# Two transformer blocks on eight cores: layouts of loads, place of gate rows, order of work around the first attention

### What does this kernel compute?

```python
mod = silu(c) @ ada_w + ada_b            # shift, scale, gate for attention and for the feed-forward
h = (layer_norm(x)) * (1 + sc_msa) + sh_msa
x = x + g_msa * (attention(h, 16 heads of 9) @ wo + wo_b)
h = (layer_norm(x)) * (1 + sc_mlp) + sh_mlp
block 0: x = x + g_mlp * (gelu(h @ fc1_w + fc1_b) @ fc2_w + fc2_b)        # 144 -> 576 -> 144
block 1: 4 experts 144 -> 576 -> 144, the two with the highest gate logits weighted by their softmax
         x = x + g_mlp * sum_e cw[e] * (gelu(h @ w1[e] + b1[e]) @ w2[e] + b2[e])
```

### What does the change do?

Host-side layouts make `x`, the projection weights and `w2` contiguous for a partition, `x` comes in one load behind the constants, the condition row rides with the constants, and block 1's projection weights are loaded separately, later. The gate rows are made inside the loop instead of before it. GpSimd splits the second head group half by half ahead of the loop's maxima, and does its fills of tails and masks at the start. Behind the loop the order on VectorE and TensorE is changed and `keep_warm` products are put between the stages. GpSimd waits for each gate product before the next.

```diff
-CB_BANK, GATE_BANK = 5, (3, 2)
+CB_BANK, GATE_BANK = 5, (6, 4)
...
 NPROB = 3
-KQ_SLOT = {2: 2, 3: 3, 6: 4, 7: 5, 9: 6, 10: 7}
+KQ_SLOT = {2: 2, 3: 3, 5: 4, 6: 5, 8: 6, 9: 7}
...
         def _(sp):
-            sp.dma_start(X[:, 0:TU, :], x[0:SU, :].rearrange("(c p) d -> p c d", p=P)).then_inc(s["x_in0"], 16)
-            sp.dma_start(X[:, TU:T, :], x[SU:S, :].rearrange("(c p) d -> p c d", p=P)).then_inc(s["x_in1"], 16)
             sp.dma_start(cst[:, :], consts).then_inc(s["consts_in"], 16)
+            sp.dma_start(X[:, :, :].rearrange("p t d -> p (t d)"), x).then_inc(s["x_in"], 16)
             sp.dma_start(ada_c0, ada_cols[:, 0:NMOD, :]).then_inc(s["ada0_in"], 16)
-            sp.dma_start(wq_m[:, :, :], wqkv.rearrange("l p f -> p l f")).then_inc(s["wq_in"], 16)
+            sp.dma_start(wq_m[:, 0, :], wqkv[:, 0, :]).then_inc(s["wq_in"], 16)
...
             sp.dma_start(ada_gt[0:KT_, :], ada_gates[P:D + 1, :]).then_inc(s["adag_in"], 16)
-            sp.dma_start(w_tail[0:RG, 3 * D:], w_tails[:, 3 * D:]).then_inc(s["wt1_in"], 16)
-            sp.dma_start(wo_m[:, :, :], wo.rearrange("l p f -> p l f")).then_inc(s["wo_in"], 16)
-            sp.dma_start(wo_t[:, :, :], wo_tails.rearrange("l p f -> p l f")).then_inc(s["wo_in"], 16)
-            sp.dma_start(w2_0[:, 0:NM0 - 1, :], w2[0:(NM0 - 1) * P, :].rearrange("(m p) d -> p m d", p=P)).then_inc(s["w2_in"], 16)
-            sp.dma_start(w2_0[0:R0 + 1, NM0 - 1, :], w2[(NM0 - 1) * P:HID + 1, :]).then_inc(s["w2_in"], 16)
+            sp.dma_start(wo_m[:, :, :], wo).then_inc(s["wo_in"], 16)
+            sp.dma_start(wo_t[:, :, :], wo_tails).then_inc(s["wo_in"], 16)
+            sp.dma_start(w2_0[:, 0:NM0 - 1, :], w2_a).then_inc(s["w2_in"], 16)
+            sp.dma_start(w2_0[0:R0 + 1, NM0 - 1, :], w2_last).then_inc(s["w2_in"], 16)
...
             sp.dma_start(w_rest[:, W_GATE:], w_parts[:, W_GATE:]).then_inc(s["wt2_in"], 16)
-            sp.dma_start(w2_1[:, :, :], w2[HID + 1:, :].rearrange("(m p) d -> p m d", p=P)).then_inc(s["w2e_in"], 16)
+            sp.dma_start(wq_m[:, 1, :], wqkv[:, 1, :]).then_inc(s["wq1_in"], 16)
+            sp.dma_start(w_tail[0:RG, 3 * D:], w_tails[:, 3 * D:]).then_inc(s["wt1_in"], 16)
+            sp.dma_start(w2_1[:, :, :], w2_e).then_inc(s["w2e_in"], 16)
...
+                if i:
+                    pool.wait_ge(s["gated"], i)
...
-            pool.wait_ge(s["qk_ev"], T)
-            pool.wait_ge(a0["spv"], U * NSPLIT)
-            g1, g2, g3 = [(pool, a0["spp"], NSPLIT * (hg - 1), hg, range(T), range(T), sp_p) for hg in range(1, NHG)]
-            split_begin(*g1)
-            split_middle(*g1)
-            max_parts(0)
-            split_end(*g1)
-            pool.wait_ge(a0["spp"], NSPLIT)
-            max_parts(1)
-            split_begin(*g2)
-            max_parts(2)
-            split_middle(*g2)
-            max_parts(3)
-            split_end(*g2)
-            pool.wait_ge(a0["spp"], 2 * NSPLIT)
-            max_parts(4)
-            split_begin(*g3)
-            max_parts(5)
-            split_middle(*g3)
-            max_parts(6)
-            split_end(*g3)
-            pool.wait_ge(a0["spp"], 3 * NSPLIT)
-            for k in range(7, NSLOT):
-                max_parts(k)
-                if k >= 8:
-                    weights(k - 8)
-            at = NSLOT - 8
-            pool.wait_ge(s["w_split"], at - GATED0)
...
                 pool.memset(below[:, e, 0:e], 1.0).then_inc(s["below_p"], 1)
+            for u in range(U):
+                pool.wait_ge(s["qk_ev"], TU * (u + 1))
+                pool.wait_ge(a0["spv"], NSPLIT * (u + 1))
+                ts = norm_tiles(0, u)
+                split_group(pool, a0["spp"], NSPLIT * u, 1, ts, ts, sp_p)
+                pool.wait_ge(a0["spp"], NSPLIT * (u + 1))
+            g2, g3 = [(pool, a0["spp"], NSPLIT * hg, hg, range(T), range(T), sp_p) for hg in range(2, NHG)]
+            max_parts(0)
+            split_begin(*g2)
+            max_parts(1)
+            split_middle(*g2)
+            max_parts(2)
+            split_end(*g2)
+            pool.wait_ge(a0["spp"], 3 * NSPLIT)
+            max_parts(3)
+            split_begin(*g3)
+            max_parts(4)
+            split_middle(*g3)
+            max_parts(5)
+            split_end(*g3)
+            pool.wait_ge(a0["spp"], 4 * NSPLIT)
+            max_parts(6)
+            for k in range(7, NSLOT):
+                max_parts(k)
+                weights(k - 7)
+            at = NSLOT - 7
...
             pool.wait_ge(s["zero_q"], zq)
-            for i in range(at, at + 10):
+            for i in range(at, at + 12):
...
             rstd_of(2, 0)
-            for i in range(at + 10, at + 15):
+            for i in range(at + 12, at + 19):
...
                 pool.wait_ge(a1["spp"], NSPLIT * (hg - NHV[1] + 1))
-            for i in range(at + 15, GATED + N_SPLIT):
+            for i in range(at + 19, GATED + N_SPLIT):
...
         def _(act):
-            act.dma_start(c_row[:, :], cond.partition_broadcast(P)).then_inc(s["cond_in"], 16)
...
             preload(ACT.Silu, 1)
-            act.wait_ge(s["cond_in"], 16)
-            act.activation(silu_row[:, 0:D], c_row[:, :], ACT.Silu).then_inc(s["silu_a"], 1)
+            act.wait_ge(s["consts_in"], 16)
+            act.activation(silu_row[:, 0:D], c_row, ACT.Silu).then_inc(s["silu_a"], 1)
             preload(ACT.Exp, 2)
+            def gates_out(n):
+                cs = (slice(0, 3), slice(3, 4))[n]
+                act.wait_ge(s["gate_mm"], n + 1)
+                act.activation(gates[:, cs, :].rearrange("p g d -> p (g d)"), ps[:, GATE_BANK[n], 0:(cs.stop - cs.start) * D],
+                               ACT.Copy).then_inc(s["gates_a"], 1)
+            def kq_out0(n):
+                act.wait_ge(a0["kq_tr"], n + 1)
+                act.activation(kqT[:, n, :, :].rearrange("p k c -> p (k c)"), psb[KQ0_BANK[n]], ACT.Copy).then_inc(a0["kq_ev"], 1)
             modulate(0, 0)
-            for t in range(TU):
-                qk_out(0, t)
             modulate(0, 1)
-            for t in range(TU, T):
+            for t in range(T):
...
                 values_out(0, t)
-            for n, cs in enumerate((slice(0, 3), slice(3, 4))):
-                act.wait_ge(s["gate_mm"], n + 1)
-                act.activation(gates[:, cs, :].rearrange("p g d -> p (g d)"), ps[:, GATE_BANK[n], 0:(cs.stop - cs.start) * D],
-                               ACT.Copy).then_inc(s["gates_a"], 1)
-            def kq_out0(n):
-                act.wait_ge(a0["kq_tr"], n + 1)
-                act.activation(kqT[:, n, :, :].rearrange("p k c -> p (k c)"), psb[KQ0_BANK[n]], ACT.Copy).then_inc(a0["kq_ev"], 1)
-            for n in range(1, 4):
-                kq_out0(n)
+            kq_out0(1)
+            kq_out0(2)
+            kq_out0(3)
+            gates_out(0)
+            gates_out(1)
+            kq_out0(4)
...
+            outputs0(4)
             stats(1, 0)
-            outputs0(4)
...
             last_heads_out(1, 4)
+            residual_proj(1)
+            stats(1, 1)
...
             tile_sums(2, 0)
-            residual_proj(1)
-            stats(1, 1)
+            normalise(1, 1)
+            normalise_parts(1, 1)
...
             variances(2, 0)
-            normalise(1, 1)
-            normalise_parts(1, 1)
+            modulated_parts(1, 1)
             normalise(2, 0)
-            modulated_parts(1, 1)
...
-            def gate_rows(n):
+            def gate_main(n):
+                pe.wait_ge(a0["kq_ev"], n + 1)
+                pe.wait_ge(s["cb_v"], 2)
+                pe.wait_ge(s["adag_in"], 32)
                 cs = (slice(0, 3 * D), slice(3 * D, 4 * D))[n]
-                to = ps[:, GATE_BANK[n], 0:cs.stop - cs.start]
-                mm(to, cb_m[:, :], ada_g[:, cs], start=True, stop=False)
-                mm(to, cb_t[:, :], ada_gt[0:KT_, cs], start=False, stop=True).then_inc(s["gate_mm"], 1)
+                mm(ps[:, GATE_BANK[n], 0:cs.stop - cs.start], cb_m[:, :], ada_g[:, cs], start=True, stop=False)
+            def gate_tail(n):
+                cs = (slice(0, 3 * D), slice(3 * D, 4 * D))[n]
+                mm(ps[:, GATE_BANK[n], 0:cs.stop - cs.start], cb_t[:, :], ada_gt[0:KT_, cs], start=False, stop=True).then_inc(s["gate_mm"], 1)
...
             transpose_main(0, 1)
-            keep_warm(3, 4)
...
             project_tails(0, 0)
+            project_values(0)
...
             pe.wait_ge(s["cb_v"], 2)
-            project_values(0)
             project_values(1)
-            pe.wait_ge(s["qk_ev"], T)
-            pe.wait_ge(s["adag_in"], 32)
-            gate_rows(0)
-            gate_rows(1)
...
                 else:
-                    pe.wait_ge(a0["spp"], NSPLIT * hg)
+                    pe.wait_ge(a0["spp"], NSPLIT * (hg + 1))
...
                     pe.wait_ge(a0["kq_ev"], n)
-                if k == 1:
-                    pe.wait_ge(s["gates_a"], 2)
...
                     pe.wait_ge(a0["kq_ev"], 3)
+                    pe.wait_ge(s["gates_a"], 2)
...
```

(79 more changed lines are left out.)

### What did one profiled run look like?

How to read it: one execution, slowest core, us unless ns; L and a number is a source line. 1 busy time by engine, 2 the same in 40 slices (tenths; PEclk the granted TensorE clock), 3 DMA queues, 4 the chain that set the end, 5 groups by cost and what they waited for, 6 DMA issues and landing times.

```text
span 181.6 us, 3953 instructions; the slowest of 8 cores (176.9 to 181.6 us)
## 1 busy us (share of the span) xinstructions
PE 136.2 (75%) x1083; PEld 77.5 (43%) x1083; DVE 113.9 (63%) x307; ACT 81.6 (45%) x159; POOL 78.9 (43%) x201
## 2 busy tenths in 40 slices
PE   6638794876698988768999479839873059778994
PEld 2225562442333333423546355625442035443993
DVE  0075336687459999893834686355799998623552
ACT  3211342449858889672770014312577016561230
POOL 7150042887427766487760171010988930001200
PEclk9975999559879999996999978975999558999999
DMA  4864994511100111110000000700000000000000
GB/s 44 181 213 110 301 219 116 169 37 24 25 15 20 22 30 22 27 22 9 4 0 4 0 2 2 260 0 0 4 0 2 0 0 4 0 4 2 0 4 18
DMA packets 10813, 8.68 MB, mean 48 GB/s; under 512 B 5415, under 2 KB 9802, under 8 KB 10561
## 3 DMA queue, kind: packets, MB, share of 16 engines
q1 hardware_dynamic: 10647, 8.35, 17.5%
q10 hardware_dynamic: 144, 0.07, 0.9%
HBM read 7.29 MB, written 0.07 MB: 41 GB/s over the span
## 4 chain that ended last, share of the span: by engine, by line
PE 50%; DVE 18%; issue 13%; ACT 8%; DMA 5%; POOL 4%; DVEq 1%; ACTq 0%; POOLq 0%
PE ps L1114 7%; DVE qk L860 5%; DMA X<-in_x 5%; PE ps L1161 4%; PE ps L1096 4%; DVE nmx L785 4%; PE ps L990 3%; PE ps L1393 3%; ACT arena L546 3%; PE ps L999 3%; PE ps L1076 2%; PE ps L1362 2%; PE ps L1177 2%; PE ps L1287 2%; PE ps L1278 2%
## 5 line engine op out<-in xcount | busy, mean ns | idle before, releaser
L785 DVE TENSOR_REDUCE nmx<-ps 128x2 f32<-128x1024 f32 x32 | 38.3, 1219 | 9.3 <-PE ps L1076 9.0
L546 ACT ACTIVATE arena<-ps 128x512 f32<-128x512 f32 x64 | 34.8, 597 | 12.9 <-PE ps L1096 10.8
L319 POOL TENSOR_TENSOR rstd<-ve,minus_half 128x2 f32<-128x2 f32 (+1 forms) x7 | 4.9, 696 | 43.4 <-DVE ve L643 43.4
L1114 PE MATMUL ps<-arena,vS 128*32 128x256 f32 x256 | 19.4, 430 | 2.2 <-DVE o_tok L753 1.7
L962 PE MATMUL ps<-warm 128*128 128x512 bf16 x46 | 15.7, 490 | 1.6 <-DVE warm L720 1.6
L1076 PE MATMUL ps<-kqT 64*128 64x512 bf16 x64 | 14.0, 426 | 3.7 <-DVE nmx L785 3.1
L1096 PE MATMUL ps<-qmT,kqT 64*128 64x256 bf16 x128 | 13.7, 287 | 4.1 <-ACT arena L546 3.9
L490 ACT ACTIVATE hT<-ps,ab_b,ab_a 128x256 f32<-128x256 f32 (+1 forms) x6 | 3.3, 546 | 29.2 <-PE ps L970 13.9
L604 ACT ACTIVATE arena<-ps 128x1024 f32<-128x1024 f32 x8 | 8.1, 1024 | 13.5 <-PE ps L1287 13.5
L970 PE MATMUL ps<-cst,z 128*128 128x128 f32 x13 | 4.4, 360 | 11.8 <-DVE z L661 11.8
L389 POOL CAST qk<-nmx 128x2 bf16<-128x2 f32 x32 | 6.1, 192 | 15.4 <-DVE nmx L785 14.6
(11 more groups left out here) (188 smaller groups left out, 299.2 us busy)
## 6 DMA issues: line engine op xcount, KB each, us to landing
w<-in_w SPq DMA_DIRECT2D x1, 1296.0 KB, 19.2
w_m<-in_w SPq DMA_DIRECT2D x1, 1152.0 KB, 5.2
w_rest<-in_w_parts SPq DMA_DIRECT2D x1, 919.6 KB
w_m<-in_ada_cols SPq DMA_DIRECT2D x1, 870.0 KB, 8.7
qmT<-qk SPq DMA_TRANSPOSE x32, 2.2
wq_m<-in_wqkv SPq DMA_DIRECT2D x1, 432.0 KB, 9.6
arena<-in_ada_cols SPq DMA_DIRECT2D x1, 290.0 KB, 8.8
X<-in_x SPq DMA_DIRECT2D x2, 144.0 KB, 8.6
```

What stands on the lines that cost most here:

```text
L546: act.activation(prob0[:, g % NPROB, 2 * (n % 2) + hh, 2 * cp:2 * cp + 2, :].rearrange("p c q -> p (c q)"), ps[:, EX_BANK + v % NEX, :], A ...
L785: v.tensor_reduce(nmx[:, k, :], ps[:, b:b + 2, :], AX.X, ALU.max, negate=True).then_inc(a0["m_max"], 1)
L1114: last = mm(ps[RG * h:RG * (h + 1), PV_BANK, 0:SU], vS[:, hg, c, h, :], prob0[:, g % NPROB, h, c, :], start=(c == 0), stop=(c == T - 1), t ...
```

### What were the times without the change?

| | |
|---|---|
| median of 3 runs | 182.99 us (182.13 to 187.65) |
| profiled execution | 183.11 us, span of its slowest core 181.6 us |
| TensorE, VectorE, ScalarE, GpSimd busy | 136.2, 113.9, 81.6, 78.9 us |
| chain that ended last | PE 50%, DVE 18%, issue 13%, ACT 8%, DMA 5%, POOL 4% |
| granted TensorE clock, mean of the span | 0.878 on the slowest core, 0.893 and 0.889 as medians of the dies |
| granted clock 103.5 to 128.2 us | 0.79 |

### What was predicted before the run?

The prediction took TensorE as the path ahead of the loop. It summed 4 + 2.5 + 2.5 + 3.5 = 12.5 us of gains, gave back 2 us, and forecast 172.5 us, range 167.5 to 178.5.

### What happened to the run time?

Change in run time: -9.0%.

The kernel after takes 166.53 us (median of 4 runs, 164.67 to 167.09); the kernel before beside it took 182.83 us. The ratio is 0.910, 95% interval 0.901 to 0.920: 16.3 us faster, outside the predicted range of 167.5 to 178.5 us. In the profiled execution (166.18 us) the slowest core's span is 164.6 us against 181.6.

What follows compares the result with a forecast made beforehand.

Steps and rivals of the forecast that it cites:

- Start and loop: Ahead of the loop and up to its steady part: loop starts 3.5 us earlier, GpSimd's next splits come earlier; 4 us in all.
- Longer DMA rows: Loads at the kernel's start: counted as nothing, since x needs to land, at 9.4 us, whatever its rows.
- Between the attentions: Behind the loop: 2.5 us for rstd and tokens, 2.5 for statistics under down products, 3.5 for TensorE's clock.
- GpSimd's rstd and the tokens behind the loop: Behind the loop: fills moved to the start give 2 us, the value products' 1.74 us token wait overlaps; 2.5 us for both.
- Statistics under the down products: Last heads projected ahead of the down products, so statistics run under them: 2.5 us of the 3.39 us gap at 105.23.
- The up products' clock: Up products behind the loop: fillers in the gaps should keep TensorE at 2.4 GHz, worth 1.5 us.
- The second projection's clock: 288-column products at 121.99: fillers at 2.4 GHz should bring them from 2.26 us towards 1.21, worth 2 us there.
- The stated way to the slower side: Fillers at 1.2 GHz block transposes behind them, gate products at that clock delay first exponentials: 181 us; slower given 0.03.

### Why was the prediction wrong?

The prediction gave 172.5 us, with a range of 167.5 to 178.5; the kernel took 166.53, 16.3 us less than before.

**Main cause, missing from the sum.** The largest single part of the gain is the one-line wait between GpSimd's gate products (the multiplications of output weights by the modulation gates). Without it, eleven products run back to back in block 1's attention, and a VectorE operation on 128x2 elements is held for 8.48 us, with TensorE and ScalarE behind it. With the wait, the two small VectorE operations of that place took at most 0.79 us on any core, the time of one product, and from the first key transposes to the last product less the maximum the stretch fell from 29.5 to 21.5 us. Taking only this wait out of the kernel after cost 6.2 us (172.96 us); putting only it into the kernel before gained 6.6 us (176.77 us) and shortened that stretch to 23.25. The prediction had no term for it and stopped at the first projection of block 1. It was to be read on the page before:

```profile
L860 DVE SCALAR_TENSOR_TENSOR qk<-mx,qk 128x2 bf16<-128x2 f32 x8 | 9.8, 1227 | 0.1
```

Eight operations on 128x2 elements have a mean of 1227 ns, 9.8 us in all, where their median in the trace is 164 ns, and the chain that ended last has their line at 5%. The Trainium skill, page "SBUF — State Buffer", section "SBUF: two separate sides", says that GpSimd and a VectorE operation that reads two SBUF tensors or runs in a two-port mode share a pair of ports as an exclusive lock, held for the whole instruction, and that the loser blocks. The trace agrees that the loser blocks, and with a semaphore wait between the products a hold ended with the product that was running; but back to back, the eleven instructions held it as if they were one. That the cause is this lock is argued from the page; that GpSimd's run of products holds VectorE, and that the wait ends it, is shown by the two runs.

**Start and loop: 4 us were counted, 1.8 came.** The step was that the gate rows and the splits of queries and keys are the path, so that the loop starts 3.5 us earlier and is 4 us ahead in its steady part. The first maximum did come 6.35 us earlier, more than forecast, but the first product less the maximum only 1.85 us earlier (35.8 for 37.65, medians of the cores). It needs DMA transposes, and these landed up to 13.3 us after issue, behind weight loads that used few of the 16 DMA engines. With those 102-partition loads cut into 96 and 6 partitions, bytes and order the same, the product started at 31.45 us and the kernel took 161.47 us. Issuing the last loads from another queue changed nothing for the better (168.18 us). The prediction never asked when the loads end. Their end is what that product waits for: it starts 0.9 to 1.6 us behind the landing of the last load in the kernels before and after, with the last loads in another queue, with the old loads and with the cut loads (medians of the cores); in one run, the kernel before with only the wait between the products, it is 2.7 us. From before to after that landing moved from 36.25 to 34.5 us, and the loop by as much.

**Longer DMA rows "count as nothing".** For the end time this is nearly so: with all loads as before the kernel took 169.34 us, 1.8 us more by the ratio, with overlapping intervals. For the reason given, that x lands at 9.4 us whatever its rows, it is wrong: with the new loads the statistics start at 5.75 us instead of 9.54 on core 3. Over the cores the loads brought 4.4 of the 6.35 us to the first maximum, and the new order of work, which was to bring 3.5, brought 1.95. All of it but 1.8 us was hidden behind the transposes.

**Between the attentions: 8.5 us were counted, 5.7 came.** That is the median of the cores. On core 3 it is 6.7 us, term by term:

- GpSimd's rstd and the tokens behind the loop, 2.5 forecast: from the last reduction to the transposes of the second norm 7.3 us before, 4.6 after, so 2.7. Right.
- Statistics under the down products, 2.5 forecast: from those transposes to those of the second half 18.6 before, 17.25 after, so 1.4. The down products fill the gap at 105.23 now, but the chain from the last projection over VectorE and GpSimd to the transposes takes 4.1 us as before (101.08 to 105.23, now 95.00 to 99.08). What counts is that the projection itself comes earlier, and it does so by 1.3 us only. A filled gap is not a shortened chain.
- The up products' clock, 1.5 forecast: the products took 2.54 us instead of 4.18, but TensorE then waited 1.55 us for VectorE's parts of the tails, so 0.3 us reached the next stage. And the fillers were not needed for it: without them the gap ahead is 0.55 us instead of the 3.39 of the kernel before, and the products also took 2.54 us.
- The second projection's clock, 2 forecast: from its start to the first key transposes 6.8 us before, 4.8 after, so 2.0. Here the fillers do it: without them it took 2.10 and 1.97 us for its two parts instead of 1.21 and 1.13, and the whole way between the attentions 1.85 us more. Leaving out all new fillers moved the whole kernel to 167.18 us, which the intervals do not part from the kernel after.

So the sum of 12.5 us less 2 was made of terms that gave 7.5 us, and it lacked the stretch that gave 8, of which the wait alone gave 6.25. Without that wait the kernel took 172.96 us, close to the 172.5 forecast; as the terms missed both ways, that nearness is in part luck. The stated way to the slower side, fillers and gate products at 1.2 GHz in the way, did not happen.

### What carries over to other kernels?

Look for a tiny operation with a large mean in the costliest groups: its time can be a hold, and what ends at the same moment on GpSimd points to the holder. A semaphore wait between GpSimd's operations, though it lengthens the run of them, can give VectorE its turn. When a first stage is made earlier, ask when the DMA queue that its successor needs runs empty, and whether each load uses all engines: a partition count such as 102 may cost more than its bytes.

### What did the runs show of the hardware?

- VectorE was held for a whole run of GpSimd operations: 8.48 us over eleven products of about 0.79 us. It hit an operation with two inputs and, in another run, a TENSOR_SCALAR with one input from SBUF (8.08 us). With a semaphore wait between the products a hold ended with the product that was running (0.60 to 0.79 us for the TENSOR_SCALAR).
- VectorE's reductions from PSUM took 0.68 to 0.69 us while such products ran with waits between them, as they did behind the last of them. What they would do beside products without waits, no run shows.
- The wait between the products raised nine of them from 6.78 to 8.29 us.
- DMA transposes land in 2.2 us on idle engines and took up to 13.3 us behind and beside loads, also with the last three loads issued from another queue.
- Two loads of 102 partitions, 1149 KB, cut at partition 96: the time fell by 4.6 us.
- The granted clock was 1.00 in the up products behind a gap of 0.55 us, and 0.60 on average (mostly the level of 1.2 GHz) behind one of 3.39; in the second projection behind a gap of 2.85 us it was 0.55.
